# Loads of 128 rows in a graph layer: rows 36 and 4 apart out of 576, in place of rows that lie together

**Trace summary.** How to read it: one execution, slowest core, us unless ns; L and a number is a source line. 1 busy time by engine, 2 the same in 40 slices (tenths; PEclk the granted TensorE clock), 3 DMA queues, 4 the chain that set the end, 5 groups by cost and what they waited for, 6 DMA issues and landing times.

```text
span 62.2 us, 845 instructions; the slowest of 8 cores (61.5 to 62.2 us)
## 1 busy us (share of the span) xinstructions
PE 55.5 (89%) x255; PEld 43.1 (69%) x255; DVE 47.1 (76%) x117; ACT 35.7 (57%) x81; POOL 7.3 (12%) x17
## 2 busy tenths in 40 slices
PE   5959499998999999999999999999999999999600
PEld 1304165666888888888888888888888888999400
DVE  0000596969999999789999995969989669886840
ACT  5400333324696854688896894879780754963730
POOL 1001553513500530000005000000000000000000
PEclk9999999999999999999999999999999999999999
DMA  0597999989999999999999999999610000000022
GB/s 0 160 314 124 306 334 251 259 326 338 306 363 368 330 304 269 302 350 302 330 332 348 316 316 314 310 326 307 234 56 0 0 0 0 11 0 0 0 79 90
DMA packets 5620, 13.49 MB, mean 217 GB/s; under 512 B 624, under 2 KB 1520, under 8 KB 5616
## 3 DMA queue, kind: packets, MB, share of 16 engines
q1 hardware_dynamic: 5616, 13.44, 69.1%
HBM read 13.18 MB, written 0.26 MB: 216 GB/s over the span
## 4 chain that ended last, share of the span: by engine, by line
PE 71%; DMA 17%; SPq 3%; DVE 2%; ACT 1%; issue 1%
PE ps_ax L463 60%; DMA raw<-in_full 17%; SPq L160 3%; PE ps_g L498 3%; PE ps_z L487 1%; PE ps_ax L498 1%; PE ps_z L489 1%; PE ps_z L488 1%; PE ps_z L509 1%; ACT hi L221 1%; DVE y_out L449 1%; PE ps_z L515 1%; ACT y_out L294 1%; DVE end_stats L441 1%; PE ps_m L515 0%
## 5 line engine op out<-in xcount | busy, mean ns | idle before, releaser
L221 ACT ACTIVATE hi<-raw 128x512 fp32r<-128x512 f32 (+1 forms) x31 | 18.5, 596 | 10.3 <-DMA raw<-in_full 10.3
L316 DVE TENSOR_TENSOR lo<-raw,hi 128x512 fp32r<-128x512 f32 x31 | 23.1, 745 | 0.7
L463 PE MATMUL ps_ax<-hi 128*128 128x512 f32 x62 | 20.3, 396 | 1.5 <-ACT hi L221 1.5
L463 PE MATMUL ps_ax<-hi,lo 128*128 128x512 f32 x62 | 20.0, 390 | 0.0
L463 PE MATMUL ps_ax<-lo,hi 128*128 128x512 f32 x62 | 20.0, 390 | 0.0
L463 PEld LDWEIGHTS ps_ax<-hi 128*128 128x128 f32 x62 | 11.2, 188 | 5.6 <-DVE hi L306 3.4
L310 DVE TENSOR_TENSOR lo<-raw,hi 128x256 fp32r<-128x256 f32 x31 | 13.0, 420 | 1.8 <-ACT hi L219 1.5
L219 ACT ACTIVATE hi<-raw 128x256 fp32r<-128x256 f32 x24 | 10.0, 419 | 7.4 <-DMA raw<-in_full 6.6
L463 PEld LDWEIGHTS ps_ax<-lo,hi 128*128 128x128 f32 x62 | 11.6, 188 | 2.6
L463 PEld LDWEIGHTS ps_ax<-hi,lo 128*128 128x128 f32 x62 | 11.6, 188 | 2.4
L306 DVE CAST hi<-raw 128x256 fp32r<-128x256 f32 x7 | 2.2, 319 | 7.1 <-DMA raw<-in_full 7.1
(11 more groups left out here) (65 smaller groups left out, 37.6 us busy)
## 6 DMA issues: line engine op xcount, KB each, us to landing
raw<-in_full SPq DMA_DIRECT2D x31, 384.0 KB, 10.6
par<-in_params SPq DMA_DIRECT2D x2, 192.0 KB, 9.4
raw<-in_first SPq DMA_DIRECT2D x1, 256.0 KB, 8.4
out<-y_out SPq DMA_DIRECT2D x2, 128.0 KB, 1.8
raw<-in_second SPq DMA_DIRECT2D x1, 128.0 KB, 9.5
par<-in_params SPq DMA_DIRECT2D x1, 128.0 KB, 8.8
par<-in_params SPq DMA_DIRECT2D x1, 68.0 KB, 11.1
```

The lines of the kernel that those rows point to most:

```text
L221: nc.scalar.activation(hi[:, s, cols], raw[:, r, cols], ACT.Copy).then_inc(hi_ready, 1)
L316: nc.vector.tensor_tensor(lo[:, s, A0:], raw[:, r, A0:], hi[:, s, A0:].bitcast(F32), ALU.subtract).then_inc(lo_ready, 1)
L463: return nc.tensor.matmul(ps_ax[b][:], x_part[:, s, x], adj_part[:, s, A0:], start=False, stop=stop)
```

**Old kernel.**

| | before |
|---|---|
| time, median of 3 runs | 64.19 us (64.04 to 64.33) |
| profiled execution, its own time | 63.98 us |
| its span, first to last instruction, slowest core | 62.2 us |
| spans of the eight cores | 61.5 to 62.2 us |
| TensorE busy | 55.5 us (89%) |
| VectorE busy | 47.1 us (76%) |
| ScalarE busy | 35.7 us (57%) |
| GpSimd busy | 7.3 us (12%) |
| memory read by the core | 13.18 MB |
| loads of a tile | 31 of 384 KB, 10.6 us from issue to landing (median) |
| chain that ended last | TensorE 71%, DMA 17% |

**Task.**

```python
def conv(x, a, eps, W, b):            # x 4096x128, a 4096x4096, float32
    ax = a @ x
    h = ax + (1.0 + eps[0]) * ax
    for i in range(3):
        h = relu(h @ W[i].T + b[i])
    return h
out1, out2 = conv(x, adj, eps1, W1, b1), conv(x2, adj, eps2, W2, b2)
x = layernorm(x + concatenate((out1, out2), axis=1) @ Wm.T + bm)
```

**Patch.** The input stays as it is in memory. Tiles other than the core's own are now formed out of spans of 576 rows: a load takes the 128 rows 36g + 4q + row, with g from 0 to 15 and q from 0 to 7, so four loads take 8 of every 9 groups of four rows. The ninth groups (64 rows a span) are read by two half loads a tile, in tiles 16 to 18. The last half load takes the 64 rows left over behind the spans. The core's own four tiles keep their contiguous rows and move from place 0 to 3 to place 12 to 15; GpSimd copies x from them there, after its share of the first tiles' rounding. Three numbers that place small work among the tiles change as well.

```diff
-    EPS_AT, RES_AT, MEANS_AT = 20, 10, 13
+    EPS_AT, RES_AT, MEANS_AT = 27, 16, 20
+    OWN_AT = [12, 13, 14, 15]
+    PARTS_AT = [16, 17, 18]
+    FOURS, GROUPS = 9, 16
+    SPAN = GROUPS * FOURS * 4
...
+        rows = full.rearrange("t p c -> (t p) c")
+        others = [i for i in range(FULL) if i not in OWN_AT and i not in PARTS_AT]
+
+        def span(n):
+            start = CT * P + n * SPAN
+            return rows[start:start + SPAN].rearrange("(g q o) c -> g q o c", q=FOURS, o=4)
+
+        def ninth_fours(n):
+            start = CT * P + n * SPAN
+            return span(n)[:, FOURS - 1, :, :] if start + SPAN <= FULL * P else rows[start:start + HALF]
...
-                if RAW <= i < RAW + CT:
-                    sp.wait_ge(x_own_taken, i - RAW + 1)
-                if i < FULL:
-                    sp.dma_start(raw[:, i % RAW, :], full[i]).then_inc(raw_landed[i % RAW], 16)
+                if i - RAW in OWN_AT:
+                    sp.wait_ge(x_own_taken, OWN_AT.index(i - RAW) + 1)
+                if i in OWN_AT:
+                    sp.dma_start(raw[:, i % RAW, :], full[OWN_AT.index(i)]).then_inc(raw_landed[i % RAW], 16)
+                elif i in PARTS_AT:
+                    for half in range(2):
+                        sp.dma_start(raw[half * HALF:(half + 1) * HALF, i % RAW, :],
+                                     ninth_fours(2 * PARTS_AT.index(i) + half)).then_inc(raw_landed[i % RAW], 16)
+                elif i < FULL:
+                    n, row = divmod(others.index(i), 4)
+                    sp.dma_start(raw[:, i % RAW, :], span(n)[:, 0:FOURS - 1, row, :]).then_inc(raw_landed[i % RAW], 16)
...
-            for t in range(CT):
-                if t > 0:
-                    split_hi(t)
-                pool.wait_ge(raw_landed[t], 16)
-                nc.gpsimd.tensor_copy(x_own[:, t, :], raw[:, t, X0:X0 + D]).then_inc(x_own_taken, 1)
-            for i in range(CT, X_ON_DVE):
-                split_hi(i)
+            for i in range(1, X_ON_DVE):
+                split_hi(i)
+            for t in range(CT):
+                i = OWN_AT[t]
+                pool.wait_ge(raw_landed[i % RAW], landed(i))
+                nc.gpsimd.tensor_copy(x_own[:, t, :], raw[:, i % RAW, X0:X0 + D]).then_inc(x_own_taken, 1)
```

More of the change, by code:

```diff
@@ L24, in graph_layer_kernel @@
     CT, HT = W // P, HW // P
+    HALF = P // 2
     BLOCK = 2 * D + W
@@ L140, in graph_layer_kernel, with landed @@
         slot = lambda i: i % SPLIT
+        rows = full.rearrange("t p c -> (t p) c")
[6 more added lines that the diff above has]
+            return span(n)[:, FOURS - 1, :, :] if start + SPAN <= FULL * P else rows[start:start + HALF]
+        def landed(i):
+            return 16 * sum(2 if j in PARTS_AT or j >= FULL else 1 for j in range(i % RAW, i + 1, RAW))
         block = ctx.enter_context(nc.Block())
@@ L211, in split_hi @@
             def split_hi(i):
-                act.wait_ge(raw_landed[i % RAW], (i // RAW + 1) * 16 + (16 if i >= FULL else 0))
+                act.wait_ge(raw_landed[i % RAW], landed(i))
                 if i >= SPLIT:
```

**Effect.** Run time went up by 12.2%.

| | before | after |
|---|---|---|
| time, median | 64.17 us (64.04 to 64.33, 4 runs) | 72.19 us (71.85 to 72.57, 4 runs) |
| ratio to before | 1 | 1.122, 95% interval 1.118 to 1.127 |
| profiled execution, its span | 63.98 us, 62.2 us | 71.85 us, 70.1 us |
| spans of the eight cores | 61.5 to 62.2 us | 66.7 to 70.1 us |
| chain that ended last | TensorE 71%, DMA 17% | TensorE 23%, DMA 64% |

What follows compares the result with a forecast made beforehand. It took the sixth load to bound the kernel before 14.35 us and TensorE alone after. From 64.2 us it took off 0.8 us for faster early loads, giving 63.4 us, between 62.3 and 64.7.

Steps and rivals of the forecast that it cites:

- The change leaves the bytes and the 3 KB pieces alone; it sets neighbouring pieces apart: In the tile loads: bytes and pieces stay; neighbouring pieces go from 3 to 12 KB apart, groups of eight from 24 to 108 KB.
- The new addresses act before 14.35 us, "and there only": Addresses matter only during the sixth load, 10.60 us from issue to landing; afterwards TensorE alone, 1.37 us a tile, sets the end.
- The reads spread better and the early rate rises by a tenth to a fifth, worth 0.8 us: At the start: more evenly spread reads lift 220 and 284 GB/s, giving back about 0.8 of 1.3 us lost over four tiles.
- The order of tiles and the small work, at most 0.1 us: Own-row copies move to tiles 12 to 15, VectorE's small work goes later; beside the chain, at most 0.1 us.
- The way to the other side, 65.2 us: Separated pieces read a tenth slower at the start, sixth tile about 1 us later: 65.2 us; slower by over 0.5%: chance 0.22.
- If the memory doesn't care for the order of the rows, nothing on the chain moves: Case of no effect from row order on the chain: time stays at 64.1 us; within 0.5%: chance 0.2.

**Why the prediction was wrong.**

The main cause is the form of the load, not the place of its rows. The source of the change has two steps, 16 outer groups of 8 rows each, where a load of before has one step, 128 rows at one fixed distance; with the new form a 3 KB packet of a load took 181 to 204 ns in the median where it had taken 121. Rows that all but lie together, loaded with 16 groups of 8, made the kernel 7.4% slower (their loads came every 1.53 us as in the changed kernel, but the last three had one step and came faster); rows 12 KB apart, loaded with one step, left it at a ratio of 1.0005. With 32 and 64 outer groups in place of 16 and the rows still far apart, the ratio was 1.002 and the packets took 121 ns.

Point by point:

- **"The change leaves the bytes and the 3 KB pieces alone; it sets neighbouring pieces apart": this step failed.** The bytes and the 3968 packets are the same, but the load's form changed too, and the form alone brings the cost: 197 ns a packet in the mean in place of 148. The prediction weighed the addresses and never the shape, so this term stood in its sum at nothing.
- **The new addresses act before 14.35 us, "and there only": this failed with it.** The prediction had TensorE set the end from there on, at 1.37 us a tile, so that a load a little later ends nothing. That is true of the kernel before, but 1.37 us a tile is 287 GB/s, and the loads ran at about 320: a tenth of margin. After, they came every 1.53 us (257 GB/s), below what TensorE consumes, and the loss added up tile by tile over the whole loop, not only at its start.
- **The reads spread better and the early rate rises by a tenth to a fifth, worth 0.8 us: the gain did not come.** How the reads lie over the memory is in no trace; that they would spread was the author's guess. The rate is measured. With the rows apart and one step, the medians of the eight cores were 236 GB/s from 3 to 8 us and 295 from 8 to 12, against 257 and 276 before. The sixth tile reached ScalarE at 12.7 us against 13.2, but the timed ratio was 1.0005 (0.997 to 1.005). Whatever comes sooner at the start is not seen in the time.
- **The order of tiles and the small work, at most 0.1 us: borne out as far as the noise allows.** That alone gave a ratio of 1.0007 (0.997 to 1.005).
- **The way to the other side, 65.2 us, had the sign and not the mechanism.** It let rows that don't lie together be read more slowly by a tenth, at the start only. The distance cost nothing (ratio 1.0005); the form cost a fifth of the rate (320 to 257 GB/s), all the way. The stated range ended at 64.7 us, below even this way's own time.
- **"If the memory doesn't care for the order of the rows, nothing on the chain moves": this held for the distance**, and the change as made is more than a distance. (The 64.1 us given for it should be 64.2 by the sum's own start.)

Where the 8.0 us are, from the two traces. ScalarE began the large part of tile 30 at 44.09 us before and at 52.99 after: the loads are 8.90 us late there. Before, TensorE came to that tile at 46.43 us, 1.72 us after it was rounded (44.09 + 0.62); that slack is used up, and after, TensorE starts on it at 53.66, 7.23 us later. The last tile adds 0.70 us: the first layer starts at 57.76 us in place of 49.83. That makes 7.93 us, and the spans differ by 70.1 - 62.2 = 7.9.

Before, ScalarE at tile 30, and TensorE at the last tiles (start us, us, engine and line):

```profile
44.09 0.62 ACT L221 ACTIVATE hi<-raw 128x512 fp32r<-128x512 f32 x1
...
44.62 0.39 PE L463 MATMUL ps_ax<-hi,lo 128*128 128x512 f32 x1
...
46.43 0.39 PE L463 MATMUL ps_ax<-hi 128*128 128x512 f32 x1
...
49.83 0.28 PE L487 MATMUL ps_z<-h_hi,w_hi 128*128 128x256 f32 x1
```

After, the same places (ScalarE's row stands at its time):

```profile
52.02 0.50 PE L491 MATMUL ps_ax<-hi 128*128 128x512 f32 x1 [0.35 <-ACT hi L249]
...
52.99 0.61 ACT L249 ACTIVATE hi<-raw 128x512 fp32r<-128x512 f32 x1
...
53.66 0.50 PE L491 MATMUL ps_ax<-hi 128*128 128x512 f32 x1 [0.41 <-ACT hi L249]
...
57.76 0.28 PE L515 MATMUL ps_z<-h_hi,w_hi 128*128 128x256 f32 x1
```

Before, no bracket stands behind the tile's first matmul (46.43 us): it waited for nothing. After, the first matmuls of the last two tiles shown wait 0.35 and 0.41 us for ScalarE, which had waited for its load.

Why 16 outer groups make a packet slow was not shown. The records don't say which DMA engine wrote which partitions. The nearest likeness is in the two half loads a tile, with rows together and one step, whose every load reaches only 64 partitions: nearly the same packets (189 to 208 ns in the median, against 181 to 204), nearly the same rate (248 to 267 GB/s, against 244 to 272), and nearly the same spread: of the packets that started 26 to 40 us after the first, none took less than 130 ns there, 0 to 3% after the change, 88 to 90% before. That a load of 16 groups and a load of 64 partitions are slow for one and the same reason was not shown: the kernel of the halves also has twice as many loads, and the run with three loads a tile, held up by SyncE's issues, did not take that rival away. The times of single packets don't settle it either. On one core of the kernel after (core 1), the packets that started 31 to 45 us after the first crowd at 125 to 145 ns, at 165 to 185 and at 205 to 235, about once, one and a half times and nearly twice the 121 ns of before; on the other seven these crowds are not there in this form (on the slowest core nearly all lie between 160 and 220). What makes the crowds was not shown.

**What to carry to other kernels.**

Before rearranging what a load reads, compare the pace of the loads with the pace of their consumer in the stretch where the consumer sets the end: a load that is hidden by a tenth only is one small loss away from setting it. The strided source of this change was a new shape of the transfer as well as a new set of addresses; where two steps are needed, try more and smaller outer groups (here 32 or 64 in place of 16 brought the median packet back to 121 ns), and read the time of single packets, since the DMA share hardly told the two apart here (0.99 to 1.03 before and 1.03 to 1.04 after, from 30 to 38 us on the eight cores). A test that all but keeps the addresses and changes the shape, and one that does the reverse, tell the two apart in two runs.

**What the runs showed of the hardware.**

- A load of 128 rows of 3 KB ran at 121 ns a packet in the median (146 to 158 ns in the mean), whether the rows lay together, 12 KB apart, or in 64 groups; with 16 groups of 8 rows it took 181 to 204 ns (187 to 202). Earlier in the loop, over the 257th to the 896th packet, the median was 121 ns with 32 groups as in the kernel before (in the mean 178 to 196 ns and 165 to 191), and 124 to 202 ns with 16 groups.
- Loads into one half of the partitions at a time ran at 248 to 267 GB/s, against 318 to 333 for whole ones. In that kernel the loads alternate between the halves; no run loads one half alone.
- The issue of a load took SyncE 328 ns with a one-step source, 537 to 552 ns with two steps, and 516 to 596 ns with two or three loads a tile. At three loads a tile the issues followed each other nearly without a pause, 1.74 us a tile, and held up the loads.
